# Reordered head of a two-layer graph kernel, with one group's neighbour term added in PSUM

### What is the reference?

```python
s = adj @ x[:, 0]                       # layer 0: one number per row
s = where(sum(adj, axis=1) > 0, s, 0)
h0 = relu(x @ w_self.T + s[:, None] * sum(w_neigh, axis=1)[None, :])
x1 = layernorm(x + h0)
mask = adj > 0                          # layer 1
agg = (mask @ x1) / maximum(sum(mask, axis=1), 1)
comb = concat([x1 @ W_self + b_self, agg @ W_nb + b_nb]) @ W_comb + b_comb
out = layernorm(x1 + relu(comb))
```

### What does the change do?

- Layer 0's products run in the order of groups 0, 2, 3, 4, 5, 6, 7, 1. Those of groups 4 to 7 all stand in the head; the head's order of sums and folds is new.
- Group 1's layer 0 stays in `acc0`. Four matmuls with a K of 128 (`neighbour_term`) add its neighbour term there, with no mask by degree; VectorE then reads PSUM in one pass (`residual` for g == 1). Its turned sums are still reduced, for the degrees.
- Tiles 0 and 1 of row 1's aggregate stand between group 1's last sums; row 0's aggregate waits until group 1 has left `acc0`. Row 0's use of group 1's tiles stands ahead of group 2's last sums.
- ScalarE's places for its parts of `x1` and `yhl` among the conversions move (`SPLIT_BEHIND`). A small load of `comb` is new.

```diff
+L0_ORDER = [0, 2, 3, 4, 5, 6, 7, 1]
+SPLIT_BEHIND = {0: (7, 10, 7, 12), 1: (4, 7, 7, 11), 2: (6, 9, 9, 13), 3: (11, 14, 11, 15), 4: (13, 15, 13, 15),
                 5: (15, 15, 15, 15), 6: (15, 15, 15, 15)}
...
-        L0_BANK = {g: work if g == 6 else [acc0[1], work[0]] if g == 7 else [L4, L5] for g in range(GROUPS)}
+        L0_BANK = {1: acc0, 3: work, 5: work, 7: work}
+        L0_BANK.update({g: [L4, L5] for g in range(0, GROUPS, 2)})
         L1_BANK = [L4, T, L5, L4]
-        TP_BANK = {g: [T, L5 if g else acc0[0]] for g in range(GROUPS)}
+        TP_BANK = [T, L5]
...
             pool.dma_start(wn_r, wnT).then_inc(S["wn_in"], 16)
+            pool.dma_start(comb[:, :], comb_d).then_inc(S["comb_in"], 16)
...
+                if g == 1:
+                    dve.wait_ge(S["summed"], tiles[-1] + 1)
+                    dve.wait_ge(x_got[g], 16)
+                    for k in tiles:
+                        nc.vector.scalar_tensor_tensor(out=x[:, k * D:(k + 1) * D], in0=of_tile(acc0, k), scalar=0.0,
+                                                       in1=x[:, k * D:(k + 1) * D], op0=ALU.max, op1=ALU.add
+                                                       ).then_inc(S["u_ready"], 1)
+                    return
...
+            dve.wait_ge(S["comb_in"], 16)
+            dve.wait_ge(S["wprod_taken"], 1)
+            nc.vector.tensor_scalar(wnparts[:, :], wnsum[:, :], comb[:, 0:1], None, ALU.mult
+                                    ).then_inc(S["wnparts_ready"], 1)
             take_xT(2)
...
             for g in range(GROUPS):
+                if g == 2:
+                    close_row(1)
                 copy_sums(g)
-                if g == 2:
-                    close_row(1)
-                degrees(g)
+                if g == 1:
+                    residual(g, FIRST)
+                    columns_sum(g)
+                else:
+                    columns_sum(g)
+                    degrees(g)
                 if g in PAIRED:
-                    residual(g, FIRST)
+                    if g != 1:
+                        residual(g, FIRST)
                     normed(g, FIRST)
...
-                    if g == 0:
-                        take_l0(5, 0)
-                        take_l0(5, 1)
                     split_x1(g, 0)
                     split_x1(g, 1)
-                    if g == 0:
-                        take_l0(6, 0)
-                        take_l0(6, 1)
                     take_l1(g, ALL)
-                    if g == 0:
-                        take_l0(7, 0)
-                        take_l0(7, 1)
                     neighbour_scale(g)
...
-                if g == 6:
+                if g == 3:
 
                     pe.wait_ge(S["xT_taken"], 2 * TURNED)
-                elif n == 14:
-                    pe.wait_ge(S["bias_steps"], 1)
-                elif n == 15:
-                    pe.wait_ge(S["l0_taken"], 13)
-                elif n >= 2:
+                elif g == 1:
+                    pe.wait_ge(*((S["wscale_steps"], 1), (S["bias_steps"], 1))[half])
+                elif g == 2:
                     pe.wait_ge(S["l0_taken"], n - 1)
+                elif g > 3:
+                    pe.wait_ge(S["l0_taken"], n - 3)
                 for k in range(2):
                     for h in range(DH):
                         o = h * IW + (2 * half + k) * P
                         last = mm(L0_BANK[g][half][:, k * D:(k + 1) * D], x_turned.get(g, x0T)[:, o:o + P],
-                                  w0[:, h * D:(h + 1) * D], start=(h == 0), stop=(h == DH - 1))
+                                  w0[:, h * D:(h + 1) * D], start=(h == 0 and (k == 0 or g != 1)),
+                                  stop=(h == DH - 1 and g != 1), skip_group_check=(g == 1))
                 last.then_inc(S["l0_ready"], 1)
+            def neighbour_term(tiles):
+                pe.wait_ge(S["wnparts_ready"], 1)
+                for k in tiles:
+                    pe.wait_ge(S["srow_ready"], TPG + k + 1)
+                    mm(of_tile(acc0, k), srow[:, k * P:(k + 1) * P], wnparts[:, :], start=False, stop=True,
+                       skip_group_check=True).then_inc(S["summed"], 1)
...
             layer0_products(0)
             layer0_products(1)
             row_sums()
-            neighbour_sums(0, 0, 4)
             turn_x(2)
             turn_x(3)
-            layer0_products(2)
-            layer0_products(3)
+            neighbour_sums(0, 0, 4)
+            for n in range(2, 6):
+                layer0_products(n)
             neighbour_sums(0, 4, 10)
-            for n in range(4, 8):
-                layer0_products(n)
-            neighbour_sums(0, 10, 16)
             fold_weights()
-            neighbour_sums(0, 16, 20)
+            neighbour_sums(0, 10, 14)
+            layer0_products(6)
+            layer0_products(7)
+            neighbour_sums(0, 14, 16)
             sum_maxima()
             layer0_products(8)
             layer0_products(9)
-            neighbour_sums(0, 20, 26)
+            neighbour_sums(0, 16, 18)
+            layer0_products(10)
+            layer0_products(11)
             fold_bias()
-            neighbour_sums(0, 26, JT)
+            neighbour_sums(0, 18, 26)
+            layer0_products(12)
+            neighbour_sums(0, 26, 28)
+            layer0_products(13)
+            neighbour_sums(0, 28, JT)
             def row_until(g, j0, j1):
                 for j in range(j0, j1):
+                    if j >= TPG * (g - 1):
+                        y_of(j)
                     aggregate_row(work, g, j, j == 0, False)
 
             def diagonal(g):
@@ -808,45 +848,49 @@
 
 
             columns(0)
-            for n in range(10, 14):
-                layer0_products(n)
+            layer0_products(14)
+            layer0_products(15)
             neighbour_sums(1, 0, 6 * CT)
             turn_x1(0, 0)
             turn_x1(0, 1)
-            layer0_products(14)
             for k in range(TPG):
                 layer1_products(0, k)
-            layer0_products(15)
-            neighbour_sums(1, 6 * CT, JT)
+            neighbour_sums(1, 6 * CT, 13 * CT)
+            pe.wait_ge(S["l0_taken"], 14)
+            row_until(1, 0, 1)
+            neighbour_sums(1, 13 * CT, 14 * CT)
+            row_until(1, 1, 2)
+            neighbour_sums(1, 14 * CT, JT)
+            neighbour_term((0, 1))
             columns(1)
-            pe.wait_ge(S["l0_taken"], 16)
-            row_0(0, (0, 1, 2))
-            row_until(1, 0, 2)
+            neighbour_term((2, 3))
+            row_until(1, 2, TPG)
             turn_x1(1, 0)
-            row_until(1, 2, TPG)
+            pe.wait_ge(S["u_ready"], 2 * TPG)
+            row_0(0, (0, 1))
             layer1_products(1, 0)
             layer1_products(1, 1)
             turn_x1(1, 1)
-            row_0(0, (3,))
+            row_0(0, (2, 3))
             neighbour_sums(2, 0, 9 * CT)
             layer1_products(1, 2)
             layer1_products(1, 3)
             diagonal(1)
+            row_0(1, range(TPG))
 
             neighbour_sums(2, 9 * CT, JT)
-            row_0(1, (0,))
+            pe.wait_ge(S["own_ready"], TPG)
+            row_until(2, 0, 1)
             columns(2)
-            row_0(1, (1, 2))
-            pe.wait_ge(S["own_ready"], TPG)
-            row_until(2, 0, 6)
+            row_until(2, 1, 6)
             turn_x1(2, 0)
             row_until(2, 6, 2 * TPG)
             layer1_products(2, 0)
             layer1_products(2, 1)
-            row_0(1, (3,))
             turn_x1(2, 1)
             neighbour_sums(3, 0, 7 * CT)
```

More of the change, by code:

```diff
@@ L37 @@
 PAIRED = (1, 2)
-SPLIT_BEHIND = {0: (6, 9, 6, 12), 1: (5, 8, 9, 12), 2: (7, 10, 11, 14), 3: (12, 15, 12, 15), 4: (13, 15, 13, 15),
+L0_ORDER = [0, 2, 3, 4, 5, 6, 7, 1]
+SPLIT_BEHIND = {0: (7, 10, 7, 12), 1: (4, 7, 7, 11), 2: (6, 9, 9, 13), 3: (11, 14, 11, 15), 4: (13, 15, 13, 15),
                 5: (15, 15, 15, 15), 6: (15, 15, 15, 15)}
@@ L103, in build @@
         wnsum = sb("wnsum", [P, D], F32)
+        wnparts = sb("wnparts", [P, D], F32)
+        comb = sb("comb", [P, 2], F32)
         biasb = sb("biasb", [P, D], F32)
@@ L150, in build @@
         names = """w0_in xc_in wn_in ident_in raw_in bcomb_in ones_set zeros_set prep xs_ready
-            turned xT_taken l0_ready l0_taken wprod_ready wprod_taken wmax_ready wsum_ready wscale_steps
+            comb_in wnparts_ready turned xT_taken l0_ready l0_taken wprod_ready wprod_taken wmax_ready wsum_ready wscale_steps
             wscale_ready wparts_ready bcs_ready bias_steps biasb_ready mask_ready s_ready srow_ready comb_ready
-            comb_taken ssum_ready scol_ready dmax_ready rdeg_ready nb_scale_ready pre_ready u_ready st_ready mv_ready
+            comb_taken ssum_ready scol_ready dmax_ready rdeg_ready nb_scale_ready pre_ready summed u_ready st_ready mv_ready
             inv_steps rstd_ready x1_ready tp_ready x1hi_ready x1lo_ready l1_ready yhi_ready ylo_ready l1_taken
@@ L237, in x1_high @@
```

(67 more changed lines are left out.)

### What did one profiled run look like?

How to read it: one execution, slowest core, us unless ns; L and a number is a source line. 1 busy time by engine, 2 the same in 40 slices (tenths; PEclk the granted TensorE clock), 3 DMA queues, 4 the chain that set the end, 5 groups by cost and what they waited for, 6 DMA issues and landing times.

```text
span 358.5 us, 6890 instructions
## 1 busy us (share of the span) xinstructions
PE 341.5 (95%) x2775; PEld 269.4 (75%) x2775; DVE 205.5 (57%) x783; ACT 165.6 (46%) x205; POOL 13.8 (4%) x26
## 2 busy tenths in 40 slices
PE   7789899899999999999999999999999999999992
PEld 4556576566847867867896788678877888888882
DVE  3315796893967647536805750475016999461965
ACT  1345858968798776577654663200011224220200
POOL 8000000000000000000000300000000000000000
PEclk9989999899999999999999999999999999999999
DMA  7999999999999978996992893000000112200110
GB/s 226 413 407 409 410 408 343 389 411 410 407 410 409 407 251 315 343 347 241 369 350 99 314 325 127 1 2 2 0 2 3 59 60 88 91 31 29 47 44 30
DMA packets 23856, 80.89 MB, mean 226 GB/s; under 512 B 2720, under 2 KB 3376, under 8 KB 23824
## 3 DMA queue, kind: packets, MB, share of 16 engines
q1 hardware_dynamic: 21456, 72.16, 53.1%
q0 software_dynamic: 2368, 8.28, 6.1%
HBM read 76.24 MB, written 4.19 MB: 224 GB/s over the span
## 4 chain that ended last, share of the span: by engine, by line
PE 78%; DVE 8%; DMA 7%; ACT 4%; issue 1%; SPq 1%
PE work L719 36%; PE acc L719 10%; PE L L768 7%; DMA mask<-adjT_dram 7%; PE L L719 6%; PE L L657 3%; PE S L703 3%; ACT mask L233 3%; PE S L719 2%; PE T L719 2%; PE T L768 2%; PE T L712 1%; PE acc L671 1%; DVE stats L403 1%; DVE mask L390 1%
## 5 line engine op out<-in xcount | busy, mean ns | idle before, releaser
L719 PE MATMUL work<-yhl,mask 128*128 128x256 f16 x1312 | 147.0, 273 | 0.0
L719 PEld LDWEIGHTS work<-yhl,mask 128*128 128x128 fp8e4 x1312 | 128.4, 98 | 16.3
L233 ACT ACTIVATE mask<-arena 128x1024 fp8e4<-128x1024 int32 x95 | 98.5, 1055 | 45.1 <-DMA arena<-adjT_dram 44.6
L719 PE MATMUL acc<-yhl,mask 128*128 128x256 f16 x384 | 46.4, 279 | 0.0
L719 PEld LDWEIGHTS acc<-yhl,mask 128*128 128x128 fp8e4 x384 | 37.9, 100 | 7.7 <-issue 2.5
L233 ACT ACTIVATE mask<-mask 128x1024 fp8e4<-128x1024 int32 x33 | 34.0, 1053 | 8.7 <-DMA mask<-adjT_dram 8.7
L425 DVE TENSOR_TENSOR x1T_lo<-T,x1T_hi 128x512 f16<-128x512 f32 x8 | 5.5, 689 | 55.5 <-ACT x1T_hi L238 55.5
L283 ACT ACTIVATE mask<-mask,shift,rstd 128x256 f32<-128x256 f32 x20 | 10.4, 589 | 32.6 <-DVE shift L603 32.6
L238 ACT CAST x1T_hi<-T 128x512 f16<-128x512 f32 x8 | 4.6, 578 | 44.0 <-PE T L751 44.0
L432 DVE SCALAR_TENSOR_TENSOR yhl<-L,yhl 128x256 f16<-128x256 f32 x24 | 10.1, 423 | 23.3 <-ACT yhl L244 23.3
L703 PE MATMUL S<-mask,xs 128*32 128x512 fp8e4 x256 | 18.7, 382 | 3.9 <-ACT mask L233 3.9
(11 more groups left out here) (143 smaller groups left out, 363.6 us busy)
## 6 DMA issues: line engine op xcount, KB each, us to landing
arena<-adjT_dram SPq DMA_DIRECT2D x95, 512.0 KB, 6.6
mask<-adjT_dram SPq DMA_DIRECT2D x33, 512.0 KB, 8.2
mask<-xtile_dram POOLq DMA_DIRECT2D x7, 512.0 KB, 7.7
mask<-xT_dram POOLq DMA_DIRECT2D x6, 512.0 KB, 19.8
out_dram<-mask SPq DMA_DIRECT2D x10, 256.0 KB, 2.1
mask<-xtile_dram SPq DMA_DIRECT2D x1, 512.0 KB, 3.8
mask<-wc_dram POOLq DMA_DIRECT2D x1, 512.0 KB, 15.9
out_dram<-spare SPq DMA_DIRECT2D x2, 256.0 KB, 2.7
```

The source lines that it names most:

```text
L233: nc.scalar.activation(mask8[:, o:o + CT * IW], stage[slot_of(n)], ACT.Sign, saturate=False).then_inc(S["mask_ready"], 1)
L719: last = mm(dst, mask8[:, o:o + P], yhl[:, (2 * j + part) * D:(2 * j + part + 1) * D], start=(clear and part == 0), stop=(stop and part == ...
```

### How long did it take before?

| | before |
|---|---|
| three runs, us | 358.26, 361.16, 360.05 (median 360.05) |
| profiled execution, us | 360.25, span 358.5 |
| TensorE busy, share of the span | 341.5 us, 95% |
| VectorE / ScalarE busy | 205.5 / 165.6 us |
| DMA, mean over the span | 226 GB/s, 80.89 MB |
| TensorE busy in 0 to 20, 20 to 50, 50 to 80 us | 15.90, 26.16, 27.75 us |
| TensorE busy in 80 to 300 us | 219.57 of 220 us |

### What did the forecast say?

TensorE was taken as the bound, so only its idle time in the first 80 us could be won. Savings of 4.7 and up to 1.0 against 4.5, 0.9 and 1 to 2 were summed to +0.5: 360.5 us, range 355.5 to 364.0.

### What happened to the run time?

Change in run time: +1.2%.

| | before | after |
|---|---|---|
| median of four runs each, us | 359.17 | 364.54 (363.17 to 366.30) |
| ratio to before, 95% interval | | 1.0125 (1.0077 to 1.0173) |
| profiled execution, us (span) | 360.25 (358.5) | 366.30 (364.4) |
| TensorE busy in the span, us | 341.5 | 344.1 |

The change makes the kernel slower by 1.25%. The changed kernel measured a second time, in the experiments, gave 1.0149 (1.0121 to 1.0178).

What follows compares the result with a forecast made beforehand.

Steps and rivals of the forecast that it cites:

- the head: TensorE's first stretch: four more layer 0 products fill most of 4.7 us of waits; group 0's sums end 1.5 to 3 us later.
- group 1's last masks: Two row tiles (1.9 us) stand in TensorE's last mask waits of 0.45 and 0.55 us, saving up to 1.0 us.
- The wait behind it: Behind group 0's sums, TensorE idles some 3.5 us during VectorE's unshortened chain to x1; before, it waited only 0.30 us.
- the lost cover of the splitting of x1: After group 0's x1, the product that covered its splitting is gone, costing near 1 us.
- The neighbour term: Four added matmul groups on TensorE, an estimated 0.9 us from the 0.23 us pitch of layer 0's matmuls.
- Groups 1 and 2: TensorE has less to do before x1, since row 0 waits for acc0: 1 to 2 us more waiting.

### Why was the prediction near in most terms and short on the size?

It forecast 360.5 us (355.5 to 364.0), a loss of about 0.5 us, with 0.58 for a change within 1%, 0.24 for faster and 0.18 for slower by over 1%. Measured were 364.54 us, a ratio of 1.0125 (1.0077 to 1.0173): just above the range, and on the side to which it gave the smallest chance. The main cause of the loss is that TensorE was left without work while VectorE formed group 0's x1: it stood for 3.76 us, and its clock then ran at half speed. Putting two of the moved products (3.7 us of work), with their copies on VectorE, back behind the sums, and nothing else, gave 359.87 us, a ratio of 1.0002 to the kernel before, where the changed kernel, measured a second time, had 1.0149. A second loss of about 2 us in group 2 came from running row 0's product over group 1's four tiles ahead of group 2's last sums; putting that order back alone gave 1.0061.

The forecast's own terms did not add up to its number. It set 4.7 us saved in the head and up to 1.0 at group 1's last masks against 4.5, 0.9 and 1 to 2 us. That is a loss of 0.7 to 1.7 us, not 0.5.

- **The head was right in number, and in part by luck.** The forecast filled 4.7 us of waits and had the sums of group 0 end 1.5 to 3 us later. They ended 2.60 us later with four more products done, 4.4 us saved if the products are counted by start times (7.0 us) and 4.8 by their lengths (7.4 us). (In four other executions with the same head they ended 1.4 to 1.7 us later.) Of the three waits that it named, 4.7 us together, 2.8 us went; 1.15 and 0.76 us of waiting for masks remained. About 1.5 us came from a stretch at half clock in the head before, which the forecast did not see: four products took 8.86 us there, and 7.4 in the new head.
- **The wait behind it was right.** Some 3.5 us were expected, 3.76 measured. For the lost cover of the splitting of x1, near 1 us was expected. With the clock kept up, the stretch from the turn of x1 to the next sums took 7.42 us, and before, less its two extra products (3.55 us by start times), 6.31: 1.1 us.
- **The clock was left out.** The sum priced the wait as idle time alone. The granted clock fell from 1.00 to 0.50 (2.4 to 1.2 GHz) in the wait and came back at about 62 us; layer 1's products took twice their pitch meanwhile. Matmuls without use in the wait, which move no work, kept it at 1.00, shortened that stretch by 2.0 us and the kernel by 3.1. The Trainium skill, in "TensorE: Matmul & The Clock Gate", part 1 on the clock gate, says that "the default state is throttled, and activity releases the throttle"; by that rule the trace agrees, with 0.50 right behind the wait and 1.00 where the wait was filled.
- **The neighbour term was mis-sized, and cost little all the same.** The estimate of 0.9 us took two of the profile's matmul instructions for two matmuls; in float32 one matmul of the program counts as two. The four took about 1.8 us of TensorE (0.94 and 0.87 us a pair by start times). Yet with the term back on VectorE the kernel took 365.72 us, ratio 1.0144 (1.0094 to 1.0194), no faster: the term on TensorE shortens VectorE's chain by about 1 us, from 7.1 to 6.05, and fills time in which TensorE would have waited.
- **Groups 1 and 2 were mis-sized.** The forecast added 1 to 2 us. The waits for x1 were 1.42 and 0.38 us in group 1, against 0.56 before, and 1.43 and 0.56 us in group 2, against none: 3.2 us more. Group 2's came from running row 0's four tiles ahead of the sums. With them behind the sums the waits went, and the kernel took 362.28 us, ratio 1.0061.
- **Group 1's last masks were right, and the clock hid a gain there.** The waits of 0.45 and 0.55 us are gone, filled by row 1's first tiles. Right behind these waits the kernel before ran at half clock: 24 instructions of row 0's product took 4.45 us at 67.23 us, and 24 of the same shape take 2.78 at full clock. That 1.7 us was not in the forecast either, and it is why group 1 cost only 0.74 us more in spite of the term and the longer waits.
- **Group 4 was not foreseen, and its cause stays open.** TensorE waits 0.95 us at 163 us for the split of x1, whose step on ScalarE stands behind conversions with late data. The wait was 0.76 us in a second trace of the same kernel, 1.05 with the term back on VectorE and 2.06 with the two products put back; it is absent before, with the gap at 52 us filled by useless matmuls, and in both kernels with row 0's tiles behind group 2's sums again. The fall of the DMA rate to 139 GB/s at 58 to 60 us does not explain it: with the two products put back the clock never fell and the rate there was 322 GB/s, and the wait was the longest.

At points of equal work, the profiled execution's 6.0 us are 2.18 up to the sums behind layer 1 of group 0 (4.4 saved; 3.5, 1.1 and 2.0 lost), 0.74 up to row 1's diagonal, 2.07 in group 2 and 1.04 behind it. Putting back both orders and keeping the neighbour term on TensorE took 359.03 us, ratio 0.9973 (0.9940 to 1.0005); whether that beats the kernel before is open.

### What carries over to other kernels?

Work that is free to stand anywhere was worth most here behind the point where a long chain on another engine starts; filling earlier small waits with it traded several short gaps for one long one. Before moving such work, add up what is left to do behind each chain and compare it with the chain's length: here 4.4 us stood behind one of 8.4. Price a gap on TensorE of several microseconds as the gap plus the slow stretch behind it, and look at the granted clock, since busy time does not show it. Look for slow stretches in the kernel before as well: filling the gap ahead of one can gain more than the gap.

### What did the runs show of the hardware?

A single gap of 3.76 us at 52 us cost another 2.0 us by the clock. That price varies from one execution to the next: in four traces with a gap of 3.75 to 3.76 us at this place, the stretch behind it took 9.41, 9.68, 9.22 and 8.25 us, against 7.42 with the gap filled, so 0.8 to 2.3 us. The kernel before had the half clock too: at 24 to 26 us, behind a stretch from 20 to 22 us in which TensorE worked 0.56 us, and at 68 to 70 us, behind one from 64 to 66 in which it worked 1.00 us.

```profile
20.00:22.00 2.00, 0.56 (x3) 0.34 (x4) 0.06 (x1) 1.06 (x1) 0.00 (x0) 1.00 1.04 406
...
24.00:26.00 2.00, 2.00 (x7) 1.53 (x6) 0.69 (x1) 0.82 (x1) 0.00 (x0) 0.50 1.03 410
...
64.00:66.00 2.00, 1.00 (x12) 0.19 (x4) 1.78 (x6) 2.00 (x3) 0.00 (x0) 1.00 1.00 350
...
68.00:70.00 2.00, 2.00 (x12) 1.37 (x10) 1.96 (x7) 2.00 (x3) 0.35 (x1) 0.50 0.96 391
```

```profile
21.76 8.86 PE L657 MATMUL L<-w,mask 128*128 128x256 f32 x32
...
67.23 4.45 PE L719 MATMUL acc<-yhl,mask 128*128 128x256 f16 x24
```

These are rows of the kernel before. A wait of 1.78 us ends in the first of them, and layer 0's 32 instructions behind it took 8.86 us, where two sets of 16 take 7.4: some 1.5 us of what the new head saved was clock. A gap does not always bring the clock down: with two products put back behind the sums TensorE worked only 0.86 us from 54 to 56 us, and the clock stayed at 1.00 up to 72 us.
